# Where the reciprocal of the graph attention's row sums is taken: GpSimd or VectorE

### Which function is being tuned?

```python
def gat_layer(x, adj, W, a_self, a_neigh, b):
    feat = jnp.einsum('nf,hfo->hno', x, W)
    attn_self = jnp.einsum('hno,ho->hn', feat, a_self)
    attn_neigh = jnp.einsum('hno,ho->hn', feat, a_neigh)
    e = attn_self[:, :, None] + attn_neigh[:, None, :]
    e = jax.nn.leaky_relu(e, LRELU_ALPHA)
    e = e + MASK_VAL * (1.0 - adj)[None, :, :]
    alpha = jax.nn.softmax(e, axis=-1)
    out = jnp.einsum('hnm,hmo->hno', alpha, feat) + b[:, None, :]
    out = jnp.transpose(out, (1, 0, 2)).reshape(out.shape[1], -1)
    return jax.nn.elu(out)
# per graph: h = gat_layer(x, a, layer 0); out = gat_layer(h, a, layer 1)
```

### What was edited?

The two inverses of each unit are no longer taken by POOL as a power of -1 but by DVE as a reciprocal. DVE's instruction for unit k-1 stands in step k, right behind the mask passes of unit k; it waits for the row sums (`p_ready`) and for the diagonals of two units before. POOL waits for `recip_ready` and writes the diagonals. The constant tile of -1 is gone.

```diff
--- before.py
+++ after.py
@@ -230,7 +230,6 @@
         mx = sb("mx", [P, 4, 2])
         psums = sb("psums", [P, 4, 2])
         grv = sb("grv", [P, 2, 2])
-        mone = sb("mone", [P, 2])
 
         W1now = [KS[:, :, :, :, :].rearrange("p b a g n -> p (b a g n)").bitcast(F16), work[:, 6144:8192].bitcast(F16)]
 
@@ -573,12 +572,11 @@
             nc.gpsimd.tensor_copy(delta[0:24, :, :], bc(delta8[:, :], 2, P)).then_inc(consts_ready, 1)
             nc.gpsimd.memset(ones_b[:, :], 1.0).then_inc(consts_ready, 1)
             nc.gpsimd.memset(run[:, :], 0.0).then_inc(consts_ready, 1)
-            nc.gpsimd.memset(mone[:, :], -1.0).then_inc(ids_ready, 1)
             nc.gpsimd.memset(zero[:, :], 0.0).then_inc(ids_ready, 1)
-            pool.wait_ge(ids_ready, 2)
+            pool.wait_ge(ids_ready, 1)
             nc.gpsimd.tensor_copy(zero[:, D:D + 1], ids[:, T:T + 1]).then_inc(zero_ready, 1)
             nc.gpsimd.tensor_copy(x2e[:, :, D:D + 1], ids[:, 0:T].unsqueeze(2)).then_inc(ids_ready, 1)
-            pool.wait_ge(ids_ready, 3)
+            pool.wait_ge(ids_ready, 2)
             steps = [1]
 
             def inverse_root(k, n, at):
@@ -611,10 +609,8 @@
 
             def inverse_sums(n):
 
-                pool.wait_ge(p_ready, n + 1)
+                pool.wait_ge(recip_ready, n + 1)
                 wait(pool, pt_full, n - 1)
-                nc.gpsimd.tensor_tensor(grv[:, n % 2, :], psums[:, n % 4, :], mone[:, :], ALU.pow).then_inc(recip_ready, 1)
-                pool.wait_ge(recip_ready, n + 1)
                 for i in range(2):
                     ins = nc.gpsimd.tensor_scalar(diag[:, n % 2, i, :], ident[:, :], grv[:, n % 2, i:i + 1], None, ALU.mult)
                 ins.then_inc(diag_ready, 1)
@@ -1022,6 +1018,11 @@
                         scalar=3.0e38, op0=ALU.add, op1=ALU.min, accum_out=mx[:, n % 4, i:i + 1])
                 ins.then_inc(masked, 1)
 
+            def inverse_sum(n):
+                dve.wait_ge(p_ready, n + 1)
+                wait(dve, diag_ready, n - 1)
+                nc.vector.reciprocal(grv[:, n % 2, :], psums[:, n % 4, :]).then_inc(recip_ready, 1)
+
             def elu_in(li, g):
                 dve.wait_ge(agg_done, 4 * li + 2 * g + 2)
                 wait(dve, h_ready, 2 * li + g)
@@ -1048,6 +1049,8 @@
                             attn_norm(b)
                     if k < UNITS:
                         mask_max(k)
+                    if 1 <= k <= UNITS:
+                        inverse_sum(k - 1)
                     if li >= 1 and r in (0, 4):
                         elu_out(li - 1, r // 4)
                     if r == 5 and li + 1 < len(LAYERS):
```

### What does the profiler show before the change?

One profiled execution on the slowest core, in us unless ns is written; L12 is line 12 of the kernel. 1 busy time (PEld: TensorE's weight loads), 2 busy tenths in 40 slices (PEclk: granted clock), 3 DMA queues, 4 the chain that ended last, 5 costly groups with the idle time before them and its releaser, 6 DMA issues.

```text
span 672.1 us, 13025 instructions
## 1 busy us (share of the span) xinstructions
PE 481.1 (72%) x4254; PEld 327.2 (49%) x4274; DVE 412.1 (61%) x1116; ACT 303.0 (45%) x752; POOL 222.6 (33%) x324
## 2 busy tenths in 40 slices
PE   6655876797676787767987857667305999999930
PEld 3422433365454454444555635445205788888820
DVE  4949356347946747777357587673572656565517
ACT  1402430574337844237654655554123666666610
POOL 6000000242525624335336467476220122222212
PEclk9967997899777987786998776868556999999985
DMA  8321100521003311000004700000255666666424
GB/s 239 81 77 51 31 1 1 148 74 45 17 2 126 126 64 63 1 0 3 2 2 137 239 1 25 8 17 16 73 181 197 233 239 226 243 228 243 167 68 144
DMA packets 34683, 64.55 MB, mean 96 GB/s; under 512 B 4788, under 2 KB 27140, under 8 KB 31300
## 3 DMA queue, kind: packets, MB, share of 16 engines
q1 hardware_dynamic: 31384, 57.70, 26.3%
q0 software_dynamic: 1872, 5.13, 2.2%
q10 hardware_dynamic: 1380, 1.12, 0.5%
HBM read 30.49 MB, written 9.20 MB: 59 GB/s over the span
## 4 chain that ended last, share of the span: by engine, by line
PE 44%; DVE 22%; issue 8%; POOL 8%; ACT 8%; DMA 6%; SPq 2%; another core or an unknown queue 1%; ACTq 1%; POOLq 0%; DVEq 0%
PE ps L1604 9%; PE ps L1379 6%; PE ps L1453 6%; DVE w L926 6%; PE ps L1617 5%; POOL work L619 3%; DVE work L1013 3%; PE ps L1619 2%; POOL grv L616 2%; PE ps L1423 2%; ACT w L719 2%; POOL x_rows L608 2%; DVE w L940 2%; ACT w L763 2%; DVE work L1020 2%
## 5 line engine op out<-in xcount | busy, mean ns | idle before, releaser
L1453 PE MATMUL ps<-work 128*128 128x128 f32 x512 | 89.3, 330 | 29.5 <-POOL work L619 25.1
L616 POOL TENSOR_TENSOR grv<-psums,mone 128x2 f32<-128x2 f32 x64 | 60.2, 940 | 149.5 <-ACT work L735 149.3
L1453 PEld LDWEIGHTS ps<-work 128*128 128x128 f32 x512 | 80.4, 236 | 39.3 <-POOL work L619 31.7
L619 POOL TENSOR_SCALAR work<-ident,grv 128x128 f32<-128x128 f32 x128 | 91.4, 725 | 6.3
L926 DVE TENSOR_REDUCE w<-ps 128x2 f32<-128x512 f32 (+1 forms) x96 | 63.0, 686 | 36.2 <-PE ps L1313 29.2
L735 ACT ACTIVATE work<-work,mx 128x256 f32<-128x256 f32 x128 | 63.6, 501 | 32.9 <-DVE mx L1020 32.9
L719 ACT ACTIVATE w<-ps 128x512 f32<-128x512 f32 x96 | 53.6, 595 | 49.6 <-remote 13.7
L844 ACT ACTIVATE work<-ps,b1T 128x128 f32<-128x128 f32 x184 | 52.1, 365 | 44.6 <-PE ps L1604 44.6
L743 ACT ACTIVATE work<-ps 128x512 f32<-128x512 f32 x64 | 38.0, 595 | 60.8 <-PE ps L1453 60.6
L1013 DVE SCALAR_TENSOR_TENSOR work<-ps,sself,work 128x256 f32<-128x256 f32 x128 | 55.6, 475 | 14.3 <-ACT work L729 13.8
L1617 PE MATMUL ps<-w,work 128*128 x184 | 61.1, 379 | 2.2 <-DVE work L1215 2.2
(11 more groups left out here) (195 smaller groups left out, 892.8 us busy)
## 6 DMA issues: line engine op xcount, KB each, us to landing
w<-in_w SPq DMA_DIRECT2D x14, 1024.0 KB, 7.0
KS<-w SPq DMA_DIRECT2D x12, 1024.0 KB
work<-w SPq DMA_DIRECT2D x11, 1024.0 KB, 4.5
work<-x_rows SPq DMA_DIRECT2D x23, 129.0 KB, 2.1
work<-in_w SPq DMA_DIRECT2D x2, 1024.0 KB, 8.1
w<-y_rows SPq DMA_DIRECT2D x8, 256.0 KB, 4.5
q_parts<-w SPq DMA_DIRECT2D x8, 192.0 KB, 2.8
w<-q_parts SPq DMA_DIRECT2D x8, 192.0 KB
```

The source lines that it names most:

```text
L616: nc.gpsimd.tensor_tensor(grv[:, n % 2, :], psums[:, n % 4, :], mone[:, :], ALU.pow).then_inc(recip_ready, 1)
L619: ins = nc.gpsimd.tensor_scalar(diag[:, n % 2, i, :], ident[:, :], grv[:, n % 2, i:i + 1], None, ALU.mult)
L1453: ins = nc.tensor.matmul(ps[:, pb_bank("p", n), c0:c0 + 128], es[:, n % 4, i, 128 * jt:128 * jt + 128], diag[:, n % 2, i, :], start=True, ...
```

### How long did it take before?

| | before |
|---|---|
| median of 3 runs | 672.27 us |
| the profiled execution's own time | 673.88 us |
| its span | 672.1 us |
| mean granted TensorE clock | 0.841 |
| busy: PE, DVE, ACT, POOL | 72%, 61%, 45%, 33% |
| POOL `grv` L616 (the power) in the chain that ended last | 2.2% of the span |
| POOL `work` L619 (the diagonals) in that chain | 3.3% of the span |
| POOL L616, least/median/most of one | 680/719/1844 ns |
| POOL L619, least/median/most of one | 592/610/3198 ns |
| PE L1453 (`turn_p`), idle before it, until POOL L619 | 25.1 us, 19 times |

### Did it help?

Run time went up by 2.3%.

The changed kernel takes 687.57 us (median of 4 runs, 685.26 to 688.84) against 672.13 us before (median of 4 runs): 15.4 us more, a ratio of 1.0226 with a 95% interval of 1.0193 to 1.0258. The profiled execution took 685.26 us, with a span of 683.4 us and a mean granted clock of 0.843 (before 0.841). Before unit 0's row sums are ready and after unit 63's, the two traces agree within 1 us (132.1 and 132.3 us; 206.9 and 207.7 us), so the loss lies in the stretch of the 64 units.

The account below looks back on a forecast made before the run. The prediction took no engine as full; when a unit's diagonals are ready bounds the kernel. Late places +6, DVE's own time +2 and early places -4 gave together +4 us: 676 us, range 667 to 684.

Parts of the forecast that it names:

- the ring of the graph units: In the 64 units TensorE, DVE, ACT and GpSimd hand units to one another; none is full, and when diagonals are ready counts.
- the inverse behind the next unit's masks: Moved inverse on DVE: diagonals start about 0.7 us earlier where DVE runs ahead of ACT, later where DVE is late.
- Its two places: Diagonals forecast late behind the next masks: 1.2 us later after 443.28 us, 3 us later around 456 us.
- the loss at the late places: Diagonals behind late DVE masks: about ten places at 1.2 us each, 12 us, half of it absorbed, gives +6 us.
- DVE's own time: 64 added reciprocals of 0.166 us, 10.6 us on DVE, which has 22% of the chain; charged at +2 us.
- The gain at early places: Diagonals starting earlier where the chain feels it: six places at 0.7 us, giving -4 us.
- the 14.8 us that the chain gave as the bound: GpSimd's power has 2.2% of the span in the chain of waits, 14.8 us, the most that can be won.
- The other side: Where GpSimd paces the units, the power drops off the chain and DVE's lateness is slack: near 665 us; faster 0.27.

### Why was the prediction right in its direction and wrong in its size?

**What bounds the stretch: right.** The prediction said that no engine is full in the ring of the graph units and that what counts is when a unit's diagonals are ready. With the change, GpSimd was 68.6 us less busy (222.6 to 154.0 us) and the kernel took 15.4 us more, 687.57 against 672.13 us.

**The main cause: foreseen in kind.** The prediction said that the inverse behind the next unit's masks would come late where DVE is late. That is the main cause of the outcome: a kernel with the power left on GpSimd, in which only the diagonals were held until the next unit's masks had ended, lost 12.5 us (ratio 1.0179, 1.0102 to 1.0256), most of the 15.4. DVE does its weight split, its norms and its routing ahead of those masks, so a unit's inverse was queued behind all of them: at the worst unit the diagonals started 6.2 us behind the row sums instead of 2.0.

**Its two places: one read rightly, one not.** At 443.28 us (unit 57) it put the diagonals 1.2 us later; they came 1.1 us later (3.12 us behind the sums instead of 2.02). Around 456 us it put them 3 us later, but took the wrong masks. The diagonals at 455.95 us are unit 60's; the masks that end at 458.93 are unit 62's, and those of the next unit, 61, had ended at 452.78, before unit 60's own sums at 454.26. GpSimd was late there because it was still issuing a scatter of rows (until 455.08), and with the change these diagonals came 1.2 us earlier (0.46 us behind the sums instead of 1.69).

**The step that failed: the loss at the late places, put at +6.** The prediction took ten late places at 1.2 us and half of the 12 us as absorbed; it had no row for the half. Measured alone, with the power left in place and only the diagonals held, late diagonals cost 12.5 us, and 7.7 us when only the 14 units beside weight splits were held (ratio 1.0101, 1.0062 to 1.0139), where the mean distance from the sums grew by 1.4 us (2.0 to 3.4). Two counts in the traces say how that fits the sum. Over all 64 units far more than ten were late: 29 by over 0.5 us with all diagonals held, 51.9 us in all, so three quarters of the lateness did not reach the end. But before the change `turn_p`, PE's product with the diagonals, had followed within 0.2 us of them at only 22 units, and of these 11 were late, by 13.9 us in all. So ten places at 1.2 us was close for the units at which PE waits, and the halving made the term too small. That the loss comes from just these units is read from the counts, not tested unit by unit.

How a late product costs time further on is in part open. ScalarE has the copy of the product ahead of the next exponentials, and its waits for `turn_p` grew from 60.6 to 68.3 us with the diagonals held. At one place PE, after waiting 3.25 us for a diagonal, ran its next products at 0.50 of full clock, so that one group of eight took 2.64 us instead of 1.89. That this clock effect explains the missing half is not shown; the mean clock of the whole kernel did not fall (0.841 before, 0.843 after).

**DVE's own time: the term was +2, and nothing was measured.** With 64 spare reciprocals on DVE that waited for nothing the kernel took 667.96 us against 670.15. Their duration was right (10.3 us in all for the 10.6 forecast). With the spare reciprocals also waiting for ScalarE's row sums it took 670.20 us: DVE stood 44.8 us in those waits, in a kernel whose diagonals were no later than before, for no loss.

**The gain at early places: the term was -4, and about that much shows in one stretch.** The prediction gave six places 0.7 us each. The power was worth winning: with the inverse left out and the diagonals 0.23 us behind the sums in the mean, instead of 1.42, the kernel took 657.48 us, 12.7 us less than before, close to the 14.8 us that the chain gave as the bound. Of this the change kept a part. Between the sums of units 58 and 63, where GpSimd's scatters had stood ahead of its powers, the changed kernel took 14.8 us instead of 17.8 (17.7 and 17.5 in the kernels with spare reciprocals). Between units 38 and 58 it took 102.3 instead of 92.1. Elsewhere little of the gain was needed: the change put the diagonals within 0.5 us of the sums at 22 units, and PE's product followed right behind them at only 3 of these, while of the 22 units at which PE had followed right behind them before, 12 had them over 0.5 us later.

**What the terms leave over.** Measured apart they give 12.5 for the lateness, nothing for DVE's time and about -3 for the early places, some 10 us where the change cost 15.4. The interval of the 12.5 reaches from 6.8 to 17.2 us, so whether anything is missing is open, and so is whether DVE's waits for ScalarE cost something once the diagonals are late as well.

**The other side: did not happen.** The strongest way to a faster kernel was that GpSimd paces the ring and DVE's lateness is slack. GpSimd did hold things up at its scatters, and there the change won its 3 us. DVE standing in waits was slack too (670.20 against 670.15 us). But the lateness of the diagonals was not: it cost 12.5 us alone.

**Was it the place or the engine?** Both of the places tried on DVE lose. With the reciprocal ahead of the masks instead of behind them, the kernel took 684.35 us against 669.86 (ratio 1.0209, 1.0144 to 1.0274): the diagonals came earlier, but masks then waited for ScalarE's sums of the unit before (DVE stood 71.1 us at 29 reciprocals), and ScalarE waited 42.1 us for masks instead of 32.9. GpSimd was mostly free when the sums came: before, its power began within 0.15 us of them at 49 of 64 units (scatters, inverse roots and its own diagonals stood ahead at most of the others), DVE's reciprocal after the change at 22.

The page "SBUF — State Buffer" of the Trainium skill, section "Who interferes with whom", says that a DVE instruction with two inputs in SBUF contends with a GpSimd instruction that reads SBUF, and that the later one is blocked. This trace agrees: the power took up to 1.84 us when it began beside DVE's weight split, which reads two SBUF tiles, and 0.72 us in the median. Twelve powers began beside a split, and each ended 0.5 to 0.6 us after the split did. So the power was dearest beside the splits, which made the move look best there. The delayed reciprocal was dearer still: at the worst unit the power ended, in the kernel before, at 429.88, 1.9 us behind the sums, the reciprocal of the changed kernel at 447.04, 6.1 us behind.

### What carries over to other kernels?

A small step between two engines belongs on the engine that most often has nothing else queued when its input arrives, even if it is over four times slower there (0.72 us against 0.16 us here). Before moving such a step, find for each unit when the new engine's program order reaches it, by unit number and not by what stands near it in time, and list what large work stands ahead in the worst steps. Then look at which units the consumer already starts the moment the step is done. Here lateness at those units (13.9 us, with only the diagonals held) was close to what was lost (12.5 us), while the lateness of all units (51.9 us) was not, and halving it without a row for the half was the mistake. A gain counts by the same rule: it showed where the old engine itself was late. To test a move without moving anything, hold the old step with a wait on the same event: here that alone gave 12.5 of the 15.4 us.

### What did the runs show that I had not expected?

In a kernel whose diagonals were no later than before, DVE could stand 44.8 us in waits for ScalarE, and start one unit's masks 5.4 us late, without any loss at the end (0.9992, 0.9960 to 1.0024).

GpSimd's two diagonals are one instruction form with one amount of work, and their time went with what DVE did beside them. Before, the 23 with no DVE instruction in their first half microsecond took 0.59 to 0.62 us, and each of the 36 that took over 0.65 us had one. The means: 725 ns before, 661 ns after the change, 609 ns with the reciprocal ahead of the masks, 760 ns where GpSimd began them straight behind the sums. The last of these is the kernel without the inverse; its diagonals on its page:
```profile
L617 POOL TENSOR_SCALAR work<-ident,psums 128x128 f32<-128x128 f32 x128 | 95.9, 760 | 191.7 <-ACT work L733 191.6
```
That kernel was the fastest of all (657.48 us) with the slowest diagonals: here, when they start mattered more than how long they take.
